# A decoder layer on one core: small vectors through PE, the residual in a ring of four, the last batch's outputs without memory trips, new orders on every engine

**Profile.** One profiled execution on the slowest core, in us unless ns is written; L12 is line 12 of the kernel. 1 busy time (PEld: TensorE's weight loads), 2 busy tenths in 40 slices (PEclk: granted clock), 3 DMA queues, 4 the chain that ended last, 5 costly groups with the idle time before them and its releaser, 6 DMA issues.

```text
span 621.4 us, 13545 instructions
## 1 busy us (share of the span) xinstructions
PE 540.1 (87%) x4327; PEld 448.2 (72%) x4327; DVE 432.7 (70%) x923; ACT 338.4 (54%) x684; POOL 276.9 (45%) x320
## 2 busy tenths in 40 slices
PE   6498997989899789989897979899888989898996
PEld 6485756777777668776876868687767678666785
DVE  4178594878877586959688787869596987763320
ACT  3250555648484656656483838465564738464511
POOL 5036114345444436354453636363644554435353
PEclk9699999999999998989899999989999999999999
DMA  4546536362736446472636556563727454532300
GB/s 121 111 86 113 68 89 111 80 128 73 149 60 161 74 113 121 100 134 69 127 60 129 102 105 127 94 121 86 125 73 133 99 110 88 115 58 65 98 25 18
DMA packets 74473, 60.88 MB, mean 98 GB/s; under 512 B 16032, under 2 KB 72384, under 8 KB 74432
## 3 DMA queue, kind: packets, MB, share of 16 engines
q1 hardware_dynamic: 74432, 60.36, 48.1%
HBM read 17.57 MB, written 12.85 MB: 49 GB/s over the span
## 4 chain that ended last, share of the span: by engine, by line
PE 37%; DMA 19%; DVE 16%; SPq 12%; issue 9%; POOL 4%; ACT 3%; DVEq 0%; POOLq 0%; ACTq 0%
PE work L883 9%; PE tailb L883 8%; DMA hden<-o_dram 8%; PE score L1000 6%; DVE mx L1167 6%; PE outb L1015 4%; SPq L485 4%; PE max L988 4%; DVE act L1193 3%; DMA QX<-QS 2%; PE work L891 2%; DMA OR<-r_dram 2%; DMA o_dram<-OU 2%; DMA cin<-in_ctx 2%; DVE h L1115 2%
## 5 line engine op out<-in xcount | busy, mean ns | idle before, releaser
L1167 DVE TENSOR_REDUCE mx<-max 128x2 f32<-128x512 f32 x256 | 166.2, 679 | 11.6 <-PE max L988 9.4
L782 ACT ACTIVATE E<-score 128x512 f32<-128x512 f32 x256 | 145.2, 597 | 31.0 <-PE score L1000 27.8
L988 PE MATMUL max<-KX,QX 128*128 128x512 f32 x256 | 105.3, 445 | 16.3 <-DVE mx L1167 9.0
L1000 PE MATMUL score<-QX,KX 128*128 128x256 f32 x512 | 96.5, 292 | 8.4 <-ACT E L782 5.6
L1000 PEld LDWEIGHTS score<-QX,KX 128*128 128x128 f32 x512 | 77.7, 190 | 21.6 <-ACT E L782 12.8
L988 PEld LDWEIGHTS max<-KX,QX 128*128 128x128 f32 x256 | 45.9, 189 | 46.6 <-DVE mx L1167 32.4
L1015 PE MATMUL outb<-E,VX 128*32 128x256 f32 x1024 | 67.0, 388 | 0.0
L664 POOL TENSOR_TENSOR OD<-OD,OR 128x256 f32<-128x256 f32 x32 | 23.6, 737 | 65.8 <-DMA OR<-r_dram 51.9
L685 POOL TENSOR_TENSOR step<-act 128x512 f32<-128x512 f32 x16 | 16.7, 1042 | 63.2 <-ACT act L814 63.2
L1015 PEld LDWEIGHTS outb<-E,VX 128*32 128x32 f32 x1024 | 27.8, 110 | 23.2 <-issue 5.2
L1115 DVE SCALAR_TENSOR_TENSOR h<-x,mv,rs 128x256 f32<-128x256 f32 x64 | 39.6, 659 | 5.1 <-POOL rs L633 4.8
(11 more groups left out here) (159 smaller groups left out, 1195.0 us busy)
## 6 DMA issues: line engine op xcount, KB each, us to landing
KX<-KS SPq DMA_DIRECT2D x96, 128.0 KB, 4.1
QX<-QS SPq DMA_DIRECT2D x96, 128.0 KB, 4.6
o_dram<-OU SPq DMA_DIRECT2D x32, 256.0 KB, 2.2
xin<-in_x SPq DMA_DIRECT2D x16, 256.0 KB, 2.8
x1b_late<-x1b SPq DMA_DIRECT2D x16, 256.0 KB, 3.2
OD<-o_dram SPq DMA_DIRECT2D x32, 128.0 KB
OR<-r_dram SPq DMA_DIRECT2D x32, 128.0 KB
out<-ff SPq DMA_DIRECT2D x16, 256.0 KB, 4.5
```

Of the source, the lines that this page charges most:

```text
L782: act_e.activation(E[:, h % PB, :], scoreb[h % 2][:, :], ACT.Exp, scale=HEAD_SCALE).then_inc(exp_done, 1)
L988: ins = pe.matmul(max_bank(name)[:, :], QX[n][:, i, tile(t)], KX[n][:, i:H:HB, :], start=True, stop=True)
L1000: ins = pe.matmul(scoreb[h % 2][:, T * t:T * (t + 1)], KX[n][:, h, tile(t)], QX[n][:, h % HB, :], start=True, stop=True)
L1167: dve.tensor_reduce(mx[:, t, i:H:HB], max_bank(name)[:, :].rearrange("p (h k) -> p h k", h=2), AX.X, ALU.max).then_inc(max_taken, 1)
```

**Starting point.**

| what | value |
|---|---|
| median of three runs | 623.43 us |
| profiled execution: its own time | 623.23 us |
| its span | 621.4 us |
| PE busy | 540.1 us (87%), 4327 products |
| VectorE (DVE) busy | 432.7 us (70%) |
| ScalarE (ACT) busy | 338.4 us (54%) |
| GpSimd (POOL) busy | 276.9 us (45%) |
| mean granted TensorE clock | 0.973 |
| DMA | 74473 packets, 60.88 MB |
| chain that ended last, by engine | PE 37%, DMA 19%, DVE 16%, SPq 12%, issue 9%, POOL 4% |

**Reference program.**

```python
# x: (16, 256, 256)   ctx: (16, 256, 128)
h = layernorm(x)
q, k, v = h @ W_query, h @ W_key, h @ W_value
attn = softmax(q @ k.T / 16, axis=over_queries)
x = x + attn.T @ v
h = layernorm(x)
qh, kh, vh = heads(h @ Wq + bq), heads(ctx @ Wk + bk), heads(ctx @ Wv + bv)   # 16 heads of 16
x = x + concat(softmax(qh @ kh.T / 4) @ vh) @ Wo + bo
h = layernorm(x)
xr = mu_r * h + (1 - mu_r) * previous_token(h)
xk = mu_k * h + (1 - mu_k) * previous_token(h)
x = x + sigmoid(xr @ W_r.T) * (square(relu(xk @ W_k.T)) @ W_v.T)
```

**Change tried.**

- The four biases and two mixing vectors were fetched with strided and repeated transfers, two of them over memory. Now each is one line on one partition; PE turns it into columns, or spreads it over the partitions, by products with ones.
- The residual x1b was copied by a transfer into x1b_late. Now it stays in a ring of four buffers, and the loop's body holds four batches in place of two.
- The last batch's head outputs don't go through memory: a product with a choice matrix picks values and sums from OU into a bank, and DVE inverts and multiplies. Its POOL steps run on DVE, its gate product has a bank of its own (scoreb[0]) and comes behind the key product. For batch 14 the token step, the low parts and the last sum move to DVE too, and the square to ACT.
- The zeroing of KX[1] moves from POOL to DVE's start; the first batch's q_stack1 is issued by ACT.
- FILL, ORDER and DRAIN have new orders for all engines.

```diff
-FETCH = ["wqa", "wka", "wva", "k", "v", "wq", "bias", "mu", "bvo", "wo", "wr", "wkf", "wvf", "bias2"]
+FETCH = ["wqa", "wka", "wva", "k", "v", "wq", "-", "-", "-", "wo", "wr", "wkf", "wvf"]
 FILL sync
-        fetch0.0 fetch1.0 fetch4.0 load_x.0 fetch2.0 load_x.1 load_c.0 fetch3.0 fetch7.0 fetch6.0 fetch10.0
-        fetch5.0 load_c.1 fetch8.0 fetch13.0 load_c.2 load_c.3 fetch11.0 fetch9.0 pad0.0 fetch12.0 k_stack1.0
+        fetch0.0 fetch1.0 fetch3.0 load_x.0 smalls.0 load_c.0 fetch2.0 fetch12.0 fetch4.0 load_x.1 fetch9.0
+        fetch10.0 fetch5.0 fetch11.0 load_c.1 q_zero.0 pad0.0 load_c.2 k_stack0.0 k_stack1.0 pad1.0 load_x.2
 ...
 FILL tensor
-        prepare0.0 prepare1.0 spin5.0 prepare2.0 spin1.0 hT.0 spin2.0 ctxT.0 warm3.0 gT.0 v.0 ctxT.1 t.0 kT.0
-        prepare8.0 warm7.0 pT.0 vx.0 hT.1 warm2.0 out.0 prepare9.0 prepare10.0 warm8.1 gT.1 h2T.0 v.1 qT.0 kT.1
-        t.1 warm15.1 pT.1 vx.1 warm5.1 out.1 warm11.0 max0.0 max1.0 warm4.0 max2.0 max3.0 max4.0 max5.0 max6.0
+        prepare0.0 prepare1.0 spin5.0 prepare2.0 spin1.0 hT.0 smalls.0 ctxT.0 gT.0 v.0 t.0 kT.0 prepare8.0
+        warm7.0 pT.0 vx.0 hT.1 ctxT.1 out.0 gT.1 v.1 t.1 h2T.0 kT.1 prepare9.0 qT.0 pT.1 vx.1 prepare10.0
+        warm4.1 out.1 warm26.0 max0.0 max1.0 warm4.0 max2.0 max3.0 max4.0 max5.0 h2T.1 max6.0 max7.0 max8.0
 ...
 ORDER sync
-        load_c@1 o_write0@4 load_x@0 den_read0@4 val_read0@4 o_write1@4 k_stack1@2 rec_write0@4 den_read1@4
-        k_stack0@2 rec_write1@4 rec_read0@4 val_read1@4 rows@3 q_zero@2 rec_read1@4 res_late@3 q_stack0@2
-        q_stack1@2 store@5""",
+        val_read0@4 load_x@0 o_write1@4 k_stack1@2 rec_write0@4 den_read1@4 q_zero@2 load_c@0 k_stack0@2
+        rec_write1@4 rec_read0@4 rows@3 val_read1@4 rec_read1@4 q_stack1@2 q_stack0@2 store@5 o_write0@3
+        den_read0@3""",
 ORDER tensor
-        head13@3 max5@2 out@1 head14@3 head15@3 max6@2 weigh2@3 weigh3@3 max7@2 max8@2 gate@4 max9@2 max10@2
-        h2T@1 max11@2 key@4 max12@2 max13@2 qT@1 max14@2 max15@2 turn@2 hT@0 value@4 ctxT@0 gT@0 head0@2 head1@2
+        max5@2 head13@3 out@1 head14@3 head15@3 max6@2 weigh2@3 weigh3@3 max7@2 max8@2 max9@2 gate@4 max10@2
+        h2T@1 max11@2 max12@2 key@4 max13@2 max14@2 qT@1 max15@2 hT@0 turn@2 value@4 ctxT@0 gT@0 head0@2 head1@2
 ...
 DRAIN tensor
-        max11.15 max12.15 max13.15 max14.15 key.13 max15.15 turn.15 warm13.13 value.13 head0.15 head1.15
-        warm3.15 head2.15 head3.15 head4.15 head5.15 weigh0.15 head6.15 head7.15 proj.14 head8.15 head9.15
-        weigh1.15 head10.15 head11.15 warm4.15 head12.15 head13.15 head14.15 h3T.14 head15.15 weigh2.15
-        weigh3.15 warm23.14 gate.14 warm6.14 key.14 warm23.14 value.14 warm20.15 proj.15 warm27.15 h3T.15
-        warm33.15 gate.15 warm6.15 key.15 warm23.15 value.15""",
+        max12.15 max13.15 key.13 max14.15 max15.15 turn.15 warm9.13 value.13 warm4.15 head0.15 head1.15 warm3.15
+        head2.15 head3.15 head4.15 warm3.15 head5.15 proj.14 head6.15 head7.15 weigh0.15 head8.15 head9.15
+        weigh1.15 head10.15 warm5.14 h3T.14 head11.15 head12.15 pick0.15 head13.15 weigh2.15 head14.15 head15.15
+        gate.14 weigh3.15 key.14 pick1.15 warm7.14 value.14 warm6.15 proj.15 warm27.15 h3T.15 warm26.15 key.15
+        warm4.15 gate.15 warm4.15 value.15""",
 ...
-        x1b = [sb(f"x1b{n}", [P, NT, D]) for n in range(2)]
-        x1b_late = [sb(f"x1b_late{n}", [P, NT, D]) for n in range(2)]
+        x1b = [sb(f"x1b{n}", [P, NT, D]) for n in range(4)]
 ...
+            def fetch_small():
+                for name, a in (("bk", bk), ("bq", bq), ("bv", bv), ("bo", bo), ("mur", mu_r), ("muk", mu_k)):
+                    sp.dma_start(line[name], a.unsqueeze(0)).then_inc(small_loaded, 16)
 ...
-            def move_residual(b, n):
-                ...
-                sp.dma_start(x1b_late[n][:, :, :], x1b[n][:, :, :]).then_inc(late_moved[n], 16)
 ...
+            def small_products():
+                pe.wait_ge(small_turned, 1)
+                pe.wait_ge(small_loaded, 6 * 16)
+                pe.wait_ge(ones_set, 1)
+                for i, name in enumerate(("bk", "bq", "mur", "muk")):
+                    for t in range(ND):
+                        src = probs[0:1, i, :] if name in ("bk", "bq") else line[name]
+                        pe.matmul(maxb[0][:, ND * i + t:ND * i + t + 1], src[:, P * t:P * (t + 1)], ones[:, 0:1],
+                                  start=True, stop=True)
+                for i, name in enumerate(("bv", "bo")):
+                    ins = pe.matmul(maxb[1][:, D * i:D * (i + 1)], ones, line[name], start=True, stop=True)
+                ins.then_inc(small_filled, 1)
 ...
+            def pick(b, t):
+                pe.wait_ge(out_taken, 2 * b + t + 1)
+                pe.wait_ge(max_taken, max_uses("turn", b))
+                pe.wait_ge(chosen, 1)
+                for g in range(2):
+                    for i in range(2):
+                        ins = pe.matmul(maxb[t][64 * g:64 * (g + 1), T * i:T * (i + 1)],
+                                        probs[:, 0, 64 * i:64 * (i + 1)], OU[:, 2 * t + g, :], start=True, stop=True)
+                ins.then_inc(picked[t], 1)
 ...
-                        ins = mm3(tailb[:, D * t:D * (t + 1)], XR, W["wr"], ND, tile(t), every)
+                        ins = mm3(gate_bank(b)[:, D * t:D * (t + 1)], XR, W["wr"], ND, tile(t), every)
 ...
+            def pick_reciprocals(b, t):
+                dve.wait_ge(picked[t], 1)
+                dve.wait_ge(cat_ready[t], b)
+                dve.reciprocal(OR[:, t, :], maxb[t][:, T:2 * T]).then_inc(pick_inverse[t], 1)
+
+            def pick_divide(b, t):
+                dve.wait_ge(pick_inverse[t], 1)
+                dve.wait_ge(cat_hi[t], b)
+                dve.wait_ge(cat_lo[t], b)
+                dve.tensor_tensor(OD[:, t, :], maxb[t][:, 0:T], OR[:, t, :], ALU.mult).then_inc(cat_ready[t], 1)
 ...
+            dve.memset(KX[1][:, :, :].bitcast(F32), 0.0).then_inc(padded, 1)
             run(dve, "vector", piece)
```

More of the change, by code:

```diff
@@ L59 @@
[L59 to L63, removed]
@@ L96 @@
-    "tensor": """
-        prepare0.0 prepare1.0 spin5.0 prepare2.0 spin1.0 hT.0 spin2.0 ctxT.0 warm3.0 gT.0 v.0 ctxT.1 t.0 kT.0
-        prepare8.0 warm7.0 pT.0 vx.0 hT.1 warm2.0 out.0 prepare9.0 prepare10.0 warm8.1 gT.1 h2T.0 v.1 qT.0 kT.1
-        t.1 warm15.1 pT.1 vx.1 warm5.1 out.1 warm11.0 max0.0 max1.0 warm4.0 max2.0 max3.0 max4.0 max5.0 max6.0
[L100 to L120, removed]
-        head9.5 weigh1.5 h3T.4 max2.6 head10.5 max3.6 head11.5 vx.7 max4.6 head12.5""",
@@ new lines @@
+        fetch0.0 fetch1.0 fetch3.0 load_x.0 smalls.0 load_c.0 fetch2.0 fetch12.0 fetch4.0 load_x.1 fetch9.0
+        fetch10.0 fetch5.0 fetch11.0 load_c.1 q_zero.0 pad0.0 load_c.2 k_stack0.0 k_stack1.0 pad1.0 load_x.2
+        k_stack0.1 q_stack0.0 load_x.3 load_c.3 k_stack1.1 q_zero.1 rows.0 q_stack1.1 q_stack0.1 o_write0.0
+        den_read0.0 val_read0.0 k_stack1.2 o_write1.0 rec_write0.0 load_c.4 den_read1.0 val_read1.0 load_x.4
+        k_stack0.2 rows.1 rec_write1.0 rec_read0.0 q_stack0.2 rec_read1.0 q_zero.2 q_stack1.2 o_write0.1
@@ new lines @@
+        load_c.5 den_read0.1 k_stack1.3 o_write1.1 k_stack0.3 load_x.5 den_read1.1 rec_write0.1 val_read1.1
+        val_read0.1 rec_write1.1 rec_read0.1 rows.2 q_stack1.3 rec_read1.1 q_stack0.3 store.0 q_zero.3
+        o_write0.2 load_x.6 den_read0.2 val_read0.2 o_write1.2 k_stack0.4 den_read1.2 rec_write0.2 k_stack1.4
+        val_read1.2 rec_write1.2 rec_read0.2 q_stack0.4 rec_read1.2 rows.3 q_stack1.4 load_c.6 q_zero.4
+        o_write0.3 load_x.7 den_read0.3 o_write1.3 k_stack1.5 store.1 den_read1.3 rec_write0.3 val_read0.3
@@ new lines @@
+        val_read1.3 k_stack0.5 rec_write1.3 rows.4 rec_read0.3 rec_read1.3 q_stack1.5 q_stack0.5 load_c.7
+        store.2 q_zero.5 o_write0.4 den_read0.4""",
+    "gpsimd": """
+        pad0.0 rstd1.0 rstd1.1 pad1.0 v_lo.0 values.0 rstd2.0 v_lo.1 rstd1.2 res_bias.0 rstd2.1 rstd1.3 v_lo.2
+        res_bias.1 values.1 rstd2.2 rstd1.4 divide0.0 cat_lo0.0 divide1.0 cat_lo1.0 values.2 res_bias.2 v_lo.3
+        rstd3.0 step.0 mix_lo0.0 mix_lo1.0 rstd2.3 act_sq.0 act_lo.0 values.3 rstd1.5 divide0.1 last_sum.0
+        cat_lo0.1 divide1.1 cat_lo1.1 v_lo.4 res_bias.3 rstd3.1 step.1 mix_lo1.1 mix_lo0.1 rstd2.4 act_sq.1
+        act_lo.1 divide0.2 res_bias.4 values.4 divide1.2 cat_lo0.2 cat_lo1.2 last_sum.1 rstd3.2 v_lo.5 step.2
+        mix_lo0.2 rstd1.6 rstd2.5 mix_lo1.2 values.5 act_sq.2 act_lo.2 res_bias.5 divide0.3 cat_lo0.3 divide1.3
+        cat_lo1.3 last_sum.2 rstd1.7 rstd3.3 v_lo.6 step.3""",
@@ new lines @@
+        k_stack1.14 o_write1.12 k_stack0.14 rec_write0.12 den_read1.12 val_read1.12 rec_write1.12 rec_read0.12
+        rows.13 val_read0.12 rec_read1.12 q_stack0.14 q_stack1.14 q_zero.14 o_write0.13 val_read0.13
+        den_read0.13 o_write1.13 rec_write0.13 store.11 den_read1.13 val_read1.13 k_stack1.15 rows.14
```

(151 more changed lines are left out.)

293 lines of the change are left out of this document (140 added, 153 removed).

**Forecast.** PE was taken to carry the kernel between the first and last batches, about 31 us in each 35, unshortened by the change. Savings gave 623.4 - 6 - 9.7 - 3 = 604.7, so 605 us, with 594 to 616 for 8 in 10.

**Outcome.** Slower: a run takes 0.9% more time than it did.

The change made the kernel slower by a little: 629.13 us (median of 20 runs, 625.24 to 640.02) against 624.15 us for the kernel before (20 runs, 617.32 to 628.37). The ratio is 1.009 with a 95% interval of 1.0067 to 1.0114, so 4.2 to 7.1 us. The profiled executions have 626.11 us (span 624.3) after and 623.23 us (span 621.4) before; single traces of one kernel differ by some microseconds, so what follows counts on stretches that come back in several traces. Medians and extremes are of all runs and ratios of the fast runs alone, without the few that lie over 1.5% above the fastest of the same kernel, so a ratio can differ a little from that of the medians.

The account below looks back on a forecast made before the run.

Parts of the forecast that it names:

- the sum itself: Whole kernel: 623.4 less 6 at the start, 9.7 at the end and 3 in the middle, giving 604.7 us.
- The start: Before the second batch's context lands, where PE stands 8.46 us: short bias lines and an earlier score product save 6 us.
- The end: Last batch's outputs, projection and closing steps: picking by PE, POOL steps moved, key product before gate; together 9.7 us saved.
- After the last projection: Kernel's closing steps: five POOL steps on VectorE save 2.4 us, key product ahead of the gate about 2.3 us more.
- the outputs picked by PE: Last outputs to their projection, 14.03 us: no memory trips and earlier steps of the batch before save 5 us.
- The middle: SyncE's issue queue: sixteen residual copies at 0.54 us are 8.6 us, mostly hidden by PE's work, so 3 us saved.
- The other side: New orders delay what PE needs, 1.8 us in each of 14 batches: 25 lost, 15 gained, 633 us; chance 0.06.

**Why the prediction was wrong.**

The prediction was 605 us, with 594 to 616, and faster with a chance of 0.86. The kernel took 629.13 us against 624.15, ratio 1.009 (1.0067 to 1.0114). The main cause is the new orders, by the traces some 14 us against 4.6 for the return of the loop's longer body: with the lists of before put back over the same mechanisms from the first maxima to the last, and the loop written out so that nothing returns, the kernel took 609.06 us where the kernel before took 622.02. The orders put back with the loop kept gave 612.55 beside 621.02. So the mechanisms brought 13 us of the 18.7 that were forecast, and the orders and the loop's form took more than all of it back. The step that failed is the sum itself: it had no term for the new orders and none for the longer body of the loop.

- **The start was to bring 6 us**, as PE no longer waits for the second batch's context behind the bias transfers. Right in kind, too large: the maxima of batch 0 are turned at 61.1 to 63.6 us in the six kernels with the new start, mean 62.1, against 66.6 and 65.1 in the two with the old one. That is 3.8 us. Part of the lead was lost at once: in the kernel after PE stood still for 4.10 us until 46.07 us, the granted clock was 0.50 from 46 to 60 us, the 1.2 GHz level, and the stretch from the first product of the maxima to their turn took 15.8 us in place of 13.5. In it a pair of these products came every 1.58 us, and every 1.29 us before, at a granted clock of 1.00.
- **The end was to bring 9.7 us.** After the last projection 4.7 us were forecast; it was 4.5 us (23.1 to 18.6) in every kernel with the new end: POOL's steps on VectorE and the gate behind the key. Ahead of it 5 us were forecast, for the outputs picked by PE. From the maxima of batch 13 to the last projection, with the old lists in this last part of the kernel, it was 3.4 us (91.0 to a mean of 87.6 over three kernels). With the new lists it took 94.0 us as a mean of three, so the lists cost 6.5 us there and turned the gain into a loss. With the old lists put back there alone the kernel went from a ratio of 1.009 to 1.0002.
- **The middle was to bring 3 us**, from SyncE's queue without the residual's transfer. With that alone changed (the ring of four and the longer body, all orders as before) the kernel took 620.39 us beside 621.02, ratio 1.0018 (0.9974 to 1.0062): no gain is shown. In its trace the stretch from the maxima of batch 0 to those of batch 6 took 4.5 us less than before and the rest up to batch 13 3.7 us less, and the stretch with the return of the longer body took 3.8 us more.
- **The new orders had no term in the sum.** They were taken to cost nothing, and that is the largest miss. From the maxima of batch 0 to those of batch 6, the fill, the four kernels with old lists and the ring took 197.1 us as a mean and the three with new lists 204.6: the orders cost 7.5 us there, beside the 6.5 us ahead of the last projection. In the fill PE waited 5.7 to 7.6 us for the rows of maxima that the heads need, against 1.2 to 2.4 us with the old lists; ahead of the last projection POOL waited 5.5 to 6.5 us for the reciprocals, against 0.5 to 1.4. The fill's lists put back alone made the kernel 1.5% faster than the changed one (0.9941 against 1.009). By the times, the two put back one by one brought 9.3 and 5.5 us, and all together about 14. Inside the loop, its return aside, new and old lists can't be told apart: 202.1 to 205.8 us against 202.3 to 206.7.
- **The loop's body of four batches wasn't in the sum at all.** Where it returns, batch 9 to 10 took 37.8 to 39.4 us in five kernels with it, mean 38.6, and 33.8 to 34.1 in the three without: 4.6 us. In those five PE stands once for 2.9 to 3.6 us with no wait that the profile shows; in the other three never between 250 and 540 us. The body of two returned three times without such a hole, and with no packet of instructions between 340 and 480 us; the body of four fetched again. That the refetch is the reason is read from these packets, not isolated; that the cost goes with the long body's return is shown. The Trainium skill (Runtime: NRT & Kernel Launch, Instruction fetch mechanics) says that a taken branch to a target outside the current window of two pages, of 256 instructions each, forces a fetch before the engine goes on, and gives 2048 instructions as the size of PE's instruction memory. With 4257 products and as many weight loads in 16 batches, about 530 a batch, a body of two would be some 1060 of them and a body of four some 2130, an estimate to set beside that page's figures. The trace agrees with the size of 2048, with no instruction packets for the first while it repeats and a hole of 3.05 us with packets for the second. It doesn't agree with a window of two pages, by which the body of two would have fetched at each return too; here the measurement decides.
- **The other side was named in one sentence**: orders that put transfers or maxima ahead of what PE needs, for 633 us, with a chance of 0.06. That is what happened in kind: transfers ahead of what PE needs. Its loss was put at 1.8 us in each of 14 batches, 25 us; the orders cost about 14 us, in the first batches and the last and not in the loop, and the return of the loop, which it didn't name, 4.6. That 629 lies near 633 is in part luck. The time came out within 1% of before, for which the chance given was 0.08.

Summed by these means: start -3.8, ring and mechanisms in the fill -3.7, return +4.6, picked outputs ahead of the last projection -3.4, end -4.5, orders +7.5 and +6.5, which is 3.2 us slower. The rest of the loop, 206.0 us before and a mean of 204.2 in the seven others, would take 1.8 us off that; timed, it was 4.2 to 7.1 us.

What stays open: a single trace of the same lists varies by 4 us in the fill (202.7 to 206.7), the ring alone showed shorter stretches in its trace (616.2 us against 621.4) but no difference in its times (1.0018, 0.9974 to 1.0062), and writing the loop out under the new orders brought 1.8%, 11 us, more than the 4.7 us of the return, but only 4.5 us under the old orders (against the four runs of those with the loop kept). So the shares of the two causes depend on which is taken out first: 7 to 14 us go to the orders and 4.5 to 11 to the loop's form. The changed kernel also ran at a lower mean granted clock, 0.957 as the median of its runs, against 0.969 for the kernel before in its runs beside the experiments, 0.965 with the loop written out and 0.969 with the old orders too. Among the changed kernel's own 20 runs the time is about 4 us longer for each 0.01 less of clock, and the profiled one has the highest clock (0.967) and one of the three shortest times. Whether the clock made them slow or their waits made the clock low was not separated. The changed kernel was not timed again beside the experiments; it is compared with them by its ratio to the kernel before. Which places in the lists cost was read from the traces (a reciprocals' read behind key stacks, a row behind query stacks) and not tried one by one.

**What to carry to other kernels.**

A change that carries new orders for every engine is to be costed as two changes: the mechanisms by their durations, and the orders as a risk of their own, since queues that stand in a ring (here transfers, POOL, ScalarE, PE) pass on every late item. What the traces suggest, though no run moved one such item alone: put the transfer that another engine waits for next ahead of stacks and loads for later batches, and the copy that waits for it behind the work that keeps PE fed. Before a loop's body is made longer, look whether the trace shows instruction packets while the present one repeats: a body that shows none may be one to keep.

**What the runs showed of the hardware.**

- A loop's return showed no hole for a body of two batches (34.0 us from batch 9 to 10) and cost about 4.6 us for one of four, once in the kernel; straight code, longer still, had no such hole (33.8 and 34.1 us there).
- A row of 16 KB was used by PE 6.14 us after its issue where three stacks of 128 KB stood ahead of it in SyncE's queue, and 4.85 us after it where the stacks came behind it. A read of reciprocals behind three such stacks was used by POOL 6.29 us after its issue, and 3.55 us with the old lists. Each is one place in one trace.
- Within a pause of PE of 4.10 us that ended at 46.07 us the granted clock fell (1.00 from 42 to 44 us, 0.59 from 44 to 46), and it stayed at 0.50, the 1.2 GHz level, from 46 to 60 us, where the kernel before had 1.00 from 50 to 58 us. A pair of products for the maxima came every 1.58 us at 0.50 and every 1.29 us at 1.00, so a part of the lead was paid back at half clock.
